# Decoder block: the cross-attention keys projected from fp16 pairs of the context, and the attention tail moved to the key banks

## The edit

The context is now loaded in the first phase, one batch a turn. VectorE takes each row's largest absolute value, TensorE spreads these 128 values over the partitions with one transpose, VectorE reduces them and makes a power of two, ScalarE writes the fp16 high part, VectorE the low part, and both go to DRAM with two scales. The second phase loads this pair instead of fp32, two batches ahead of the rest, projects keys with three fp16 products, and transposes the context with two accumulating fp16 products. The key exponential takes a scale and a bias from one more VectorE instruction. The product of keys and context stays fp32. The tail now uses the `bk` banks, and the turn is cut at another place: in the turn that projects keys of batch `b`, TensorE finishes queries, `attended`, `squares` and `row_norms` of `b - 1` and the feed-forward of `b - 2`; one more turn is walked. The lists of all engines in both phases are put in a new order.

```diff
+            def ctx_max(b):
+                dve.wait_ge(s_cx, 16 * (b + 1))
+                nc.vector.tensor_reduce(cmax[:, :], cx[:, :], AX.X, ALU.max, apply_absolute_value=True).then_inc(s_cmax, 1)
+            def spread_max(b):
+                pe.wait_ge(s_cmax, b + 1)
+                nc.tensor.transpose(acc[3][:, NN * P:NN * P + P], cmax[:, 0:1].to_broadcast([P, P]), id32[:, :]).then_inc(s_spread, 1)
+            def ctx_all(b):
+                dve.wait_ge(s_spread, b + 1)
+                nc.vector.tensor_reduce(call[:, :], acc[3][:, NN * P:NN * P + P], AX.X, ALU.max).then_inc(s_call, 1)
+            def ctx_high(b):
+                act.wait_ge(s_cup, b + 1)
+                nc.scalar.activation(cx_all[:, 0:E], cx[:, :], ACT.Identity, scale=cup[:, 0:1]).then_inc(s_chi, 1)
+            def ctx_low(b):
+                dve.wait_ge(s_chi, b + 1)
+                nc.vector.scalar_tensor_tensor(cx_all[:, E:2 * E], cx[:, :], cup[:, 0:1], cx_all[:, 0:E], ALU.mult,
+                                               ALU.subtract).then_inc(s_clo, 1)
...
-        tail = bt
+        tail = [bk[:, h, :] for h in range(2)]
...
             def load_ctx(kb):
-                if counts(4 * kb):
-                    sp.wait_ge(S["k_full"], 4 * kb)
+                if counts(kb):
+                    sp.wait_ge(S["kinv_ready"], kb)
+                    sp.sem_inc(S["passed_sp"], 1)
+                    sp.wait_ge(S["cxt_full"], 2 * kb)
-                sp.dma_start(cx[:, :], rows(d["ctx"], kb)).then_inc(S["cx_loaded"], 16)
+                sp.dma_start(cx_all[:, :], rows(cx_dram, kb)).then_inc(S["cx_loaded"], 16)
...
             def key_project(b, j):
                 if j == 0:
                     pe.wait_ge(S["cx_loaded"], 16 * (b + 1))
+                    if counts(2 * b - 2):
+                        pe.wait_ge(S["xt_ready"], 2 * b - 2)
                 if counts(4 * b + j):
                     pe.wait_ge(S["k_exp"], 4 * b + j)
                 for h in range(2):
-                    last = nc.tensor.matmul(bk[:, h, :], wk[:, j * P:(j + 1) * P], cx[:, h * BANK:(h + 1) * BANK],
-                                            start=True, stop=True)
+                    nc.tensor.matmul(bk[:, h, :], wk_hi[:, cols], cx_hi[:, half], start=True, stop=False)
+                    nc.tensor.matmul(bk[:, h, :], wk_lo[:, cols], cx_hi[:, half], start=False, stop=False)
+                    last = nc.tensor.matmul(bk[:, h, :], wk_hi[:, cols], cx_lo[:, half], start=False, stop=True)
...
-                    last = nc.tensor.transpose(b_kt[:, (s % 4) * P:(s % 4 + 1) * P], cx[:, s * P:(s + 1) * P], id32[:, :])
+                    nc.tensor.matmul(out_s, cx_hi[:, rows_s], idh[:, :], start=True, stop=False)
+                    last = nc.tensor.matmul(out_s, cx_lo[:, rows_s], idh[:, :], start=False, stop=True)
...
             def query_transpose(b, s):
-                if s == 0:
-                    if counts(2 * b):
-                        pe.wait_ge(S["xt_ready"], 2 * b)
...
-            def attended(b, h, k):
+            def attended(b, h):
                 if h == 0:
                     pe.wait_ge(S["g_out"], b + 1)
-                    pe.wait_ge(S["kt_out"], 8 * b + 8)
-                    if k:
-                        pe.wait_ge(S["cxt_out"], 2 * b + 4)
+                    if not last_one(b):
+                        pe.wait_ge(S["k_exp"], 4 * b + 8)
```

More of the change, by code:

```diff
@@ L37 @@
 V_DOWN = 2.0 ** -20
+C_UP = 2.0 ** 14
+K_UP = 14.0 * float(np.log(2.0))
+CXW = 2 * E + 4
 P_LEAST = 2.0 ** -100
@@ L138, in _ @@
                     sp.dma_start(dst[:, :], d[src]).then_inc(s_const, 16)
-                for dst, src in (("wk", "xwk_t"), ("bo", "bo"), ("gain", "g")):
+                for dst, src in (("bo", "bo"), ("gain", "g")):
                     sp.dma_start(shared[dst][:, :], d[src]).then_inc(s_vec, 16)
@@ L166, in _ @@
             def _(pe):
[L167 removed]
+                pe.wait_ge(s_xw, 80)
                 for q in range(NP):
@@ L253, in phase_attention @@
         xres = sb("xres", [P, E])
+        cx = sb("cx_in", [P, E])
+        cx_all = sb("cx_out", [P, CXW], FP16)
+        cdown = cx_all[:, 2 * E:2 * E + 2].bitcast(FP32)
+        kscale = cx_all[:, 2 * E + 2:CXW].bitcast(FP32)
+        cmax = sb("cmax", [P, 1])
+        call = sb("cmax_all", [P, 1])
+        cpow = sb("cpow", [P, 1])
+        cup = sb("cup", [P, 1])
         x1 = sb("x1", [P, E])
@@ L322, in phase_attention @@
         s_x1 = sem("x1_ready")
+        s_cx = sem("ctx_loaded")
+        s_spread = sem("ctx_max_spread")
+        s_cmax = sem("ctx_max")
+        s_call = sem("ctx_max_all")
+        s_cpow = sem("ctx_power")
+        s_cdown = sem("ctx_down")
+        s_cup = sem("ctx_up")
+        s_chi = sem("ctx_high")
+        s_clo = sem("ctx_low")
+        s_cst = sem("ctx_stored")
         s_ord2 = sem("ln2_order")
@@ L367, in store_xn2, with load_ctx, store_ctx @@
                 sp.dma_start(xn2_dram[bass.ds(g, 1), :, :].rearrange("o p e -> (o p) e"), xn2_all[:, :]).then_inc(s_x2st, 16)
+            def load_ctx(b):
+                if counts(b):
+                    sp.wait_ge(s_clo, b)
+                sp.sem_inc(s_passed_sp, 1)
+                sp.dma_start(cx[:, :], d["ctx"][bass.ds(b, 1), :, :].rearrange("o p e -> (o p) e")).then_inc(s_cx, 16)
+            def store_ctx(b):
+                sp.wait_ge(s_cdown, 2 * b + 2)
+                sp.sem_inc(s_passed_sp, 1)
+                sp.wait_ge(s_clo, b + 1)
+                sp.sem_inc(s_passed_sp, 1)
+                sp.dma_start(cx_dram[bass.ds(b, 1), :, :].rearrange("o p e -> (o p) e"), cx_all[:, :]).then_inc(s_cst, 16)
             def store(e):
@@ L381, in run @@
                     store_xn2(g)
+                if ln:
+                    load_ctx(i + 1)
+                if front:
+                    store_ctx(i)
                 if back:
@@ L694, in run @@
                     masked_max(c, 2)
+                    masked_max(c, 3)
+                if post:
+                    ln2_statistics(g)
+                if front:
+                    ctx_power(i)
                 if post:
@@ L716, in run @@
                 if soft:
-                    invert_sums(c, 2)
+                    masked_max(c, 7)
+                if front:
+                    ctx_down(i)
+                    rope_q(i, 0)
+                    ctx_up(i)
+                    rope_q(i, 1)
+                if back:
+                    at_low(e, 0)
+                if soft:
+                    invert_sums(c, 4)
+                    invert_sums(c, 5)
+                    invert_sums(c, 6)
+                if front:
+                    ctx_low(i)
+                if back:
+                    at_low(e, 1)
                 if post:
                     ln2_rows(g)
+                if ln:
+                    ln_statistics(i + 1)
+                    ln_moments(i + 1)
                 if soft:
-                    invert_sums(c, 3)
+                    invert_sums(c, 7)
+                if front:
+                    rope_k(i)
                 if ln:
                     ln_scale(i + 1)
[L724 to L729, removed]
-                    ln_rows(i + 1)
[L731 to L742, removed]
+                    ln_rows(i + 1)
                 if back:
                     residual(e, 0)
+                if front:
+                    q_second_out(i)
                 if ln:
+                    ctx_max(i + 1)
                     xnt_low(i + 1, 0)
-                    xnt_low(i + 1, 1)
                 if back:
                     residual(e, 1)
+                if ln:
+                    xnt_low(i + 1, 1)
             def weights():
@@ L837, in attend @@
                         pe.wait_ge(s_x1, 2 * e)
+                else:
+                    pe.wait_ge(s_call, batches if isinstance(e, int) and e + 3 > batches else e + 3)
                 pe.wait_ge(s_pte, 8 * e + 4 * n + 4)
@@ L933, in phase_rest @@
         sw_d = sb("f_sw_d", [P, E])
-        id32, id16, ones, wk, wq_hi, wq_lo, u = (shared[n] for n in "id32 id16 ones wk wq_hi wq_lo u".split())
+        id32, id16, idh, ones, u = (shared[n] for n in "id32 id16 idh ones u".split())
+        wk_hi, wk_lo, wq_hi, wq_lo = (shared[n] for n in "wk_hi wk_lo wq_hi wq_lo".split())
         bo, gain, scale_q, minus_half, magic = (shared[n] for n in "bo gain scale_q minus_half magic".split())
-        cx = sb("cx", [P, E])
+        cx_all = sb("cx_all", [P, CXW], FP16)
+        cx_hi, cx_lo = cx_all[:, 0:E], cx_all[:, E:2 * E]
+        cdown = cx_all[:, 2 * E:2 * E + 2].bitcast(FP32)
+        kscale = cx_all[:, 2 * E + 2:CXW].bitcast(FP32)
         cxt = sb("cxt", [P, NS, P])
         kneg = sb("kneg", [P, NP])
+        kbias = sb("kbias", [P, NP])
         ksum = sb("ksum", [P, NP])
@@ L1042, in walk, with last_one @@
                 ready()
[L1043 to L1048, removed]
+            run(1, True, True, True, True, False)
+            run(2, True, True, True, True, True)
```

(168 more changed lines are left out.)

427 lines of the change are left out of this document (183 added, 244 removed).

## The program it belongs to

```python
qh = jnp.einsum('bcn,oc->bon', q, Wq).reshape(b, HEADS, DIM_HEAD, -1)   # c 128, n 1024, o 512
kh = jnp.einsum('bcn,oc->bon', k, Wk).reshape(b, HEADS, DIM_HEAD, -1)   # k = v = the context
vh = jnp.einsum('bcn,oc->bon', v, Wv).reshape(b, HEADS, DIM_HEAD, -1)
qh = jax.nn.softmax(qh, axis=-2) * SCALE
kh = jax.nn.softmax(kh, axis=-1)
context = jnp.einsum('bhdn,bhen->bhde', kh, vh)
out = jnp.einsum('bhde,bhdn->bhen', context, qh).reshape(b, HIDDEN, -1)
out = jnp.einsum('bcn,oc->bon', out, Wo) + bo[None, :, None]
norm = jnp.maximum(jnp.sqrt(jnp.sum(out * out, axis=1, keepdims=True)), 1e-12)
return out / norm * g * np.sqrt(DIM)
```

## Baseline

| what | before |
|---|---|
| median of 3 runs | 2824.94 us (2821.28 to 2826.41) |
| the profiled execution: time, span | 2830.53 us, 2828.4 us |
| busy: TensorE / VectorE / ScalarE / GpSimd | 2611.0 / 2009.0 / 1684.8 / 1104.8 us |
| share of the span: TensorE / VectorE / ScalarE / GpSimd | 92% / 71% / 60% / 39% |
| key projection, `bk<-cx,x_wk`, in the whole span | x512 records, 248.5 us |
| one maximum over 128x1024 fp32 on VectorE | 1219 ns |
| one exponential of 128x1024 fp32 on ScalarE | 1115 ns |

### One profiled run, no edit

One profiled execution on the slowest core, in us unless ns is written; L12 is line 12 of the kernel. 1 busy time (PEld: TensorE's weight loads), 2 busy tenths in 40 slices (PEclk: granted clock), 3 DMA queues, 4 the chain that ended last, 5 costly groups with the idle time before them and its releaser, 6 DMA issues.

```text
span 2828.4 us, 50158 instructions
## 1 busy us (share of the span) xinstructions
PE 2611.0 (92%) x15249; PEld 1457.6 (52%) x15312; DVE 2009.0 (71%) x3905; ACT 1684.8 (60%) x4214; POOL 1104.8 (39%) x907
## 2 busy tenths in 40 slices
PE   0999999999999999967999999999999999999994
PEld 0455555555555555533555555555555555555552
DVE  6766666666666666633878787878777777778784
ACT  1656555555556665534676666666666666675753
POOL 0334434444444444421434353434343434444442
PEclk9999999999999999988999999999999999999997
DMA  4011111111111111114011010101011111111110
GB/s 173 31 53 59 59 59 59 59 59 52 52 51 59 59 59 59 49 64 160 35 48 53 36 59 30 59 30 59 35 54 37 52 37 52 37 52 37 52 45 15
DMA packets 45028, 155.04 MB, mean 55 GB/s; under 512 B 5312, under 2 KB 6592, under 8 KB 44992
## 3 DMA queue, kind: packets, MB, share of 16 engines
q1 hardware_dynamic: 44992, 154.59, 14.8%
HBM read 104.24 MB, written 50.33 MB: 55 GB/s over the span
## 4 chain that ended last, share of the span: by engine, by line
PE 39%; DMA 4%; issue 4%; POOL 4%; DVE 2%; ACT 1%; SPq 0%; POOLq 0%; DVEq 0%; ACTq 0%
PE bt L1697 7%; PE bk L1610 7%; PE ba L1657 5%; DMA cx<-ctx 4%; PE bt L1647 4%; PE bt L1634 3%; PE bt L1704 2%; POOL rnorm L1122 2%; PE ba L1679 2%; PE bu L1679 2%; PE bq L1602 2%; PE bq L1600 2%; PE bq L1601 2%; PE bt L1728 1%; POOL xs L1116 1%
## 5 line engine op out<-in xcount | busy, mean ns | idle before, releaser
L409 POOL TENSOR_TENSOR prob<-prob,rsum 128x512 f32<-128x512 f32 x256 | 277.1, 1095 | 657.3 <-DVE rsum L580 657.3
L462 ACT ACTIVATE prob<-prob,negmax 128x128 f32<-128x128 f32 x1024 | 396.2, 390 | 34.3 <-DVE negmax L576 33.2
L1105 POOL TENSOR_TENSOR qe<-qe,qinv 128x512 f32<-128x512 f32 x256 | 266.6, 1044 | 257.3 <-DVE qinv L1363 256.8
L1369 DVE TENSOR_REDUCE kneg<-bk 128x1 f32<-128x1024 f32 x128 | 156.1, 1219 | 225.4 <-PE bk L1610 225.4
L1179 ACT COPY kext<-bt 128x512 f32<-128x512 f32 x256 | 147.8, 577 | 202.3 <-PE bt L1647 199.3
L1122 POOL TENSOR_TENSOR rnorm<-ssq,x_minus_half 128x8 f32<-128x8 f32 x32 | 52.8, 1649 | 537.6 <-DVE ssq L1470 537.6
L470 ACT COPY probt<-scores 128x512 f32<-128x512 f32 x256 | 144.5, 591 | 194.2 <-PE scores L830 194.2
L1657 PE MATMUL ba<-kext,cxt 128*128 128x512 f32 x512 | 257.5, 595 | 0.0
L1610 PE MATMUL bk<-cx,x_wk 128*128 128x512 f32 x512 | 248.5, 608 | 8.0 <-ACT kexp L1172 8.0
L1697 PE MATMUL bt<-qet,gm 128*128 128x512 f32 x512 | 233.7, 599 | 0.0
L1184 ACT ACTIVATE qe<-qe,x_scale_q 128x512 f32<-128x512 f32 x256 | 182.2, 724 | 68.4 <-DVE qe L1352 64.4
(11 more groups left out here) (187 smaller groups left out, 6060.8 us busy)
## 6 DMA issues: line engine op xcount, KB each, us to landing
xa<-x SPq DMA_DIRECT2D x32, 512.0 KB, 3.7
xres<-x SPq DMA_DIRECT2D x32, 512.0 KB, 4.7
x_dram<-x SPq DMA_DIRECT2D x32, 512.0 KB, 2.9
xn_dram<-xn_all SPq DMA_DIRECT2D x32, 512.0 KB, 2.6
x_xn<-xn_dram SPq DMA_DIRECT2D x32, 512.0 KB, 3.2
cx<-ctx SPq DMA_DIRECT2D x32, 512.0 KB, 5.0
x_res<-x_dram SPq DMA_DIRECT2D x32, 512.0 KB, 5.7
out<-y SPq DMA_DIRECT2D x32, 512.0 KB, 2.6
```

The lines of the kernel that those rows point to most:

```text
L409: nc.gpsimd.tensor_tensor(prob[:, k], prob[:, k], rsum[:, k].unsqueeze(2).to_broadcast([P, NG, P]), ALU.mult).then_inc(s_norm, 1)
L462: last = nc.scalar.activation(prob[:, k, g, :], prob[:, k, g, :], ACT.Exp, bias=negmax[:, k, g:g + 1], accum_out=psums[:, k, g:g + 1])
L1105: nc.gpsimd.tensor_tensor(e, e, qinv[:, r, :].unsqueeze(2).to_broadcast([P, XH, XD]), ALU.mult).then_inc(S["q_norm"], 1)
```

## Expected

TensorE was taken to bound both phases. From 2825 us the forecast took 55 (projection), 27 (context wait) and 10 (row norms), and added 7 (first phase), 10 (drain) and 15 (new waits): 2765 us, 8 in 10 between 2735 and 2803.

## On the chip

Run time went down by 4.2%.

The changed kernel takes 2705.26 us (2704.36 to 2706.98, 4 runs) against 2824.78 us (2821.28 to 2826.41, 4 runs): ratio 0.9579, 95% interval 0.9563 to 0.9596, so 119.5 us less.

A forecast was written before the change was run, and what follows sets the result against it.

The forecast's parts named there:

- The step that failed: the waits of TensorE: Second phase: waits for the context's load (27 us) and row norms (about 10 us) go; 15 us of new waits come.
- The shorter projection (55 us in 32 turns): Second phase, key projection: six fp16 records replace four fp32 ones, saving 0.43 us a group, 1.72 us a turn, 55 us.
- the context's transposes kept their length as assumed: Second phase, TensorE: the context transposes were estimated to keep their length, so no time was added or taken out.
- "All on the bounding engine": Second phase, key projection: the whole 55 us saved was claimed to lie on TensorE, taken to bound both phases.
- New waits behind the key banks: Second phase: banks serving keys and tail, key exponentials and VectorE were allowed 0.5 us a turn, 15 us.
- The rival, a serial chain on the key banks: With first-phase context chain, waits reach 128 us in place of 15, about 2878 us; only "slower by over 0.2%" given, 0.08.
- The first phase (+7 us): First phase: an added TensorE transpose a turn and its waits cost 7 us; added VectorE work fits in 366 us idle.
- The longer drain (+10 us): End of the kernel: the longer pipeline adds about 10 us of drain.

## Review

### Why the prediction was wrong

The direction was right, the size was half. The forecast was 2765 us (2735 to 2803), the time is 2705.26 us.

- **Main cause of the outcome.** Two things of nearly equal weight. The key projection is shorter on TensorE, and the new order (the tail on the key banks, the turn cut at another place, the context's pair loaded two batches ahead, the engines' lists rearranged) lets TensorE run almost without waits. With a fourth fp16 product put into the changed kernel, so that the projection has its old length, the kernel took 2764.45 us: 59 us of the gain are the shorter projection, the other 60 us come from the rest of the change, in the main this order. The order is also what makes the projection's time count: the fp16 products alone, in the old order, took 2810.28 us against 2822.06 us, 12 us.
- **The step that failed: the waits of TensorE.** The forecast took out two listed waits for 37 us and put in 15 us for new ones, 22 us net; at equal length of the projection the new order is 64.3 us shorter. The profiled executions lie 124.3 us apart, 64 us more than the 60 us forecast: 42 us of that are this term, 17 us the first phase and 7 us the longer pipeline, and the projection gave 2 us less.
- **The shorter projection (55 us in 32 turns): right in size.** A group takes 1.29 instead of 1.72 us, the context's transposes kept their length as assumed (four take 0.45 us, before 0.44), and in the new order four groups are worth 1.72 us a turn, 53.3 us from the first to the last row norms (the changed kernel with a fourth product against the changed kernel).
- **"All on the bounding engine": true of the changed kernel, but not without the new order.** TensorE had 96% busy time, so each step and each wait of it was taken as time of its own, whatever else changes. That the parts of this change come out as a sum needs the new order, which the forecast did not say. In the old one the other engines' work closed a ring of nearly the length of the turn: statistics, smoothing on GpSimd with the queries' normalisation queued behind it, `attended`, the feed-forward on VectorE, squares, norms. Asking for the context first took its wait away and gave 6 us of 27, in large part because the wait for GpSimd's normalised queries grew from 2.5 to 15.1 us. The load, the fp16 products and later row norms together gave nothing (2823.38 us). With the ring's links on GpSimd and VectorE cut to half their columns, the old order with the fp16 products took 2757.13 us; the same cut in the changed kernel gave 7 us. So the ring held the old order once the fp16 products were in it, and it has slack in the new one. How much of the 53 us that the short links gave there is the clock, which rose from 0.98 to 1.00 with them, is not settled; with the load alone moved the clock was 1.00, and the waits moved all the same. The links were not shortened in the kernel before itself.
- **Where the 64.3 us of the order come from.** The 64.3 us are over 31 turns. TensorE's listed waits fell from 45.2 us in 29 turns, 1.56 us a turn, to 6.3 us in 28, 0.22 us. That is about 42 us in 31 turns. By the starts of the row norms a steady turn is 46.36 us before and 44.51 us in the changed kernel with the fourth product, 1.85 us less, of which the list shows 1.34. Most of the other 0.5 us lies at the same waits, which the list gives too short: it counts from the modelled end of the record before, and that end lies past the point at which the next step could have started. The lines below this list show it for the row norms. Taken from the starts of 27 turns, all listed waits cost about 2.1 us a turn before and 0.4 us after, by my estimate, which is 1.7 of the 1.85 us; the two that the forecast took out were worth about 52 us in 32 turns and not 37. Some 7 us more lie in the first and last turns. New waits behind the key banks did not come.
- **The rival, a serial chain on the key banks: did not happen.** The list of TensorE's waits in the changed kernel's second phase has one entry, for ScalarE's copy of the codes, 0.2 us a turn.
- **The first phase (+7 us): wrong sign.** It is 9.8 us shorter. The added transpose and VectorE work fit, as forecast, and the new order removed the wait for the rotated queries and keys (6.4 to 1.0 us), which had been overlooked. The added transpose itself was sized well: on TensorE's timeline it starts at 518.80 us and the next step at 519.00, 0.20 us a turn, about 6 us in 32 turns.
- **The longer drain (+10 us): not there in this size.** From the last row norms to the end it is 40.9 us before and 40.6 us after; the handover and filling took 2.9 us more.

The wait for the row norms, in one turn of the kernel before, on TensorE's timeline (start, length, line, names, in brackets the listed wait):

```profile
2044.13 1.03 PE L1719 MATMUL bu<-f_wd,codeit 128*128 128x512 bf16 x4
2045.57 1.06 PE L1728 MATMUL bt<-x_id,rnorm 128*128 128x128 f32 x8 [0.41 <-POOL rnorm L1122]
```

The four products start 0.22 us apart, though each is shown 0.38 us long, so the row norms could have started at about 2044.99 us. They started at 2045.57, some 0.58 us later, where the list has 0.41.

The Trainium skill's page "Perfetto Trace Analysis", section "Identifying the Most-Contended Engine", says that the busy share of matmuls is no good measure of how close TensorE is to its limit. The trace agrees in a small way: by the busy share TensorE's idle time fell by 1.43 us a turn (from 1.78 to 0.35 with the projection at its old length), and the turn got 1.85 us shorter.

Which of the new order's parts opens the ring, the other banks or the order of GpSimd's and VectorE's lists, is not settled. The traces show that both differ: before, no key is transposed between the first product of `attended` and the row norms; after, five groups of keys are. And in the changed kernel GpSimd does the two smoothing products back to back, ahead of the later normalisations, on its timeline:

```profile
2032.72 2.14 POOL L1237 TENSOR_TENSOR xs<-xb,f_inv_g 128x1024 f32<-128x1024 bf16 x1 [0.99 <-DVE xb L1464]
2034.82 2.14 POOL L1237 TENSOR_TENSOR xs<-xb,f_inv_u 128x1024 f32<-128x1024 bf16 x1
2036.92 1.04 POOL L1226 TENSOR_TENSOR qe<-qe,qinv 128x512 f32<-128x512 f32 x1
```

In the kernel before, three normalisations stood between the two, which started at 2012.31 and 2019.91 us.

### What to carry to other kernels

In a pipelined loop, look for the second longest way round one turn before adding up what a change takes from the busiest engine: if a chain over the other engines is nearly as long as the turn, faster matmuls alone give a fraction (12 of 55 us here), and the same matmuls give all of it once the chain has slack. Two runs tell it: the busiest engine's work put back at its old length in the new order, and the chain's links shortened in the old order with the busiest engine's work left alone. A wait on the list is a price only if nothing else is ready to wait at the next step, and the starts of the records tell its length better than the list.

### What the runs showed of the hardware

The clock fell in the old order once the fp16 products were in it. With the context's load first, the fp16 products and the later row norms put into the kernel before, TensorE's granted clock was 0.98 over the steady stretch (1400 to 2650 us), with drops to half within some turns. Windows of one such turn; behind the length come the busy times of TensorE, its weight loads, VectorE, ScalarE and GpSimd, then granted clock, DMA share and GB/s:

```profile
2029.00:2032.00 3.00, 2.69 (x10) 0.92 (x8) 2.79 (x7) 1.27 (x2) 0.00 (x0) 1.00 0.00 0
2032.00:2035.00 3.00, 2.62 (x23) 2.32 (x25) 1.89 (x4) 0.61 (x1) 0.21 (x1) 0.98 0.00 0
2035.00:2038.00 3.00, 3.00 (x9) 1.07 (x8) 1.32 (x2) 0.60 (x2) 1.44 (x1) 0.50 0.00 0
```

Ahead of the drop TensorE had waited 0.61 us for the codes and then done four transposes and sixteen matmuls with one column each. From 2035 to 2038 us the granted clock is 0.50, the lower level of 1.2 GHz, and fp16 products of 512 columns start 0.43 us apart instead of 0.22. In the kernel before and in the changed one the clock of the steady stretch is 1.00, though the former waits as well, up to 2.2 us at once; so a stop alone does not explain the drop, and its cause stays open. The Trainium skill, "TensorE: Matmul & The Clock Gate", section "A second HAM failure mode: psum-queue depth-cycling", tells of a bf16 kernel cycling through its PSUM banks, in which frequent short idle times of TensorE between groups of matmuls made the clock go back and forth (the page calls the gate HAM). This trace agrees so far as the clock goes back and forth here beside short stops, with 0.98, and is 1.00 in the old order with the fp16 products once the links were shortened. With the fp16 products alone in the old order the mean over the 1250 us is 0.984, which is an estimated 20 us of TensorE's time. A part of what the fp16 products lost there may be this; how much longer the turns became by it was not measured.
